# Two attentions over 4,096 tokens, each followed by a top-2 mixture of experts: half of the rows that the router reads are normalized and stored in the attention stages

### What does this kernel compute?

```python
# x: (2, 2048, 512) f32, 16 heads of 32, 12 experts of width 64, top 2, capacity 427
def _layernorm(x, eps=1e-05):
    m = jnp.mean(x, axis=-1, keepdims=True); v = jnp.var(x, axis=-1, keepdims=True)
    return (x - m) / jnp.sqrt(v + eps)

x = x + attn_a(_layernorm(x))   # causal, ALiBi bias, scores capped by 30*tanh(s/30), 2 sequences of 2048
x = x + ffn(_layernorm(x))      # the mixture of experts
x = x + attn_b(_layernorm(x))   # 2 positions per sequence (l = 2), causal over those two
x = x + ffn(_layernorm(x))      # the same experts again

def ffn(x):                     # T = 4096 rows
    logits = x @ gate_w.T
    rw, sel = top_k(softmax(logits), 2); rw = rw / rw.sum(-1)
    # per expert: the first cap = 427 of its rows, in order
    # out[tok] += rw * (silu(xs @ w1.T * (xs @ w3.T)) @ w2.T)
```

### What does the change do?

The array of normalized rows, from which the experts gather, now gets its first half (the 2,048 rows of the first sequence, steps 0 to 3 of routing) from the attention stages. In attention A each output tile of the first sequence is measured, normalized in place once its raw row is stored, and stored a second time; the schedule puts the two operations where its model of VectorE is emptiest. In attention B the first row tile of each pair is measured by VectorE, GpSimd takes the inverse root, ScalarE normalizes it (with scale and shift) into a tile of its own, and it is stored. Routing loads the steps 0 to 3 ready, straight into the buffer that TensorE transposes from, and measures, normalizes and stores the steps 4 to 7 only; the loads of both kinds alternate, and the constants no longer stand ahead of the first transpose. VectorE's choice of experts for step i now follows the normalization of step i + 4, where it was that of step i + 3.

```diff
+    for y in range(NT):
+        out_at = done("output", *outputs[y], 0) + 1
+        for steps, first_free, last_free, time in ((measure_step, out_at + 1, out_at + 3, 1.1),
+                                                   (normal_step, out_at + 5, out_at + 8, 0.55)):
+            choice = range(max(steps[-1], first_free), last_free + 1)
+            steps.append(min(choice, key=lambda u: (dve_busy[u], u)))
+            dve_busy[steps[-1]] += time
+    assert all(m + 1 < n for m, n in zip(measure_step[2 * NT:], normal_step[2 * NT:]))
+    xn_step = [step + 2 for step in normal_step[2 * NT:]]
...
+            def store_xn(y):
+                b, t = shown[y]
+                sp.wait_ge(xn_done, place(y) + 1)
+                sp.dma_start(xn_rows[b, t], rows[:, place(y) % RX, :]).then_inc(row_stored[place(y) % RX], 16)
...
+                    if y < NT and xn_step[y] == u:
+                        store_xn(y)
+                    if (xn_step[y] + 4 if y < NT else done_at[output_no(y)] + 4) == u and y + RX < len(shown):
                         load_row(place(y + RX))
...
-                dve.wait_ge(row_loaded[n % RX], loads_of(n))
+                if n < len(tiles):
+                    dve.wait_ge(row_loaded[n % RX], loads_of(n))
+                else:
+                    dve.wait_ge(shared_taken, output_no(n - len(tiles)) + 1)
...
             def normalise(n):
                 dve.wait_ge(rstd_done, n + 1)
+                if n >= len(tiles):
+                    dve.wait_ge(row_stored[n % RX], 16 * (shown_before(n - len(tiles)) + 1))
                 nc.vector.tensor_scalar(rows[:, n % RX, :], rows[:, n % RX, :], mv[:, n % RX, 0:1],
                                         rstd[:, n % RX:n % RX + 1], ALU.subtract, ALU.mult).then_inc(xn_done, 1)
...
+    READY = STEPS // 2
...
+            def load_xn(i):
+                if i >= RB:
+                    sp.wait_ge(turned, (i - RB + 1) * J)
+                sp.dma_start(xn[:, i % RB], steps_of(xn_d)[i]).then_inc(xn_loaded[i % RB], 16)
+
+            sp.dma_start(ident[:], w["ident"]).then_inc(ident_in, 16)
+            load_xn(0)
+            for dst, src in ((gate[:], w["gate_wide"].rearrange("(c p) e -> p c e", p=P)), (quarters[:], w["quarters"]),
                              (before_f[:], w["before"]), (expert_no[:], w["expert_no"]), (lane_no[:], w["lane_no"]),
                              (tile_no[:], w["tile_no"]), (slot_f[:], w["slot_no"]), (spare_row[:], w["spare_row"]),
                              (segment[:], w["segment"])):
                 sp.dma_start(dst, src).then_inc(consts_in, 16)
-            for i in range(1, RB):
-                load_x(i)
+            load_xn(1)
+            load_x(READY)
+            load_xn(2)
+            load_x(READY + 1)
+            load_xn(3)
+            load_x(READY + 2)
             sp.wait_ge(sets, 3)
             sp.dma_start(spare_of(xn_d), zero).then_inc(cleared, 16)
             if parts is None:
                 sp.dma_start(spare_of(xbuf), zero).then_inc(cleared, 16)
             else:
                 sp.dma_start(parts["rows"][NOWHERE:NOWHERE + 1, :], zero[0:1, 0, :]).then_inc(cleared, 16)
-            for i in range(STEPS):
-                sp.wait_ge(xn_done, (i + 1) * J)
+            for i in range(READY, STEPS):
+                sp.wait_ge(xn_done, (own(i) + 1) * J)
                 sp.dma_start(steps_of(xn_d)[i], xn[:, i % RB]).then_inc(xn_stored[i % RB], 16)
                 if i + RB < STEPS:
                     load_x(i + RB)
-                if i + RB == STEPS - 1:
+                if i == READY + 1:
                     sp.dma_start(w13[:], w["w13T"].rearrange("e (c p) f -> p e c f", p=P)).then_inc(weights_in, 16)
...
-            measure(0)
-            for i in range(STEPS):
+            measure(READY)
+            dve.wait_ge(consts_in, 9 * 16)
+            dve.wait_ge(sets, 2)
+            nc.vector.tensor_copy(slot_no[:], slot_f[:]).then_inc(casts, 1)
+            nc.vector.tensor_copy(before[:], before_f[:]).then_inc(casts, 1)
+            for i in range(READY, STEPS):
                 if i + 1 < STEPS:
                     measure(i + 1)
                 normalise(i)
-                if i >= 3:
-                    choose(i - 3)
-            for i in range(STEPS - 3, STEPS):
+                choose(own(i))
+            for i in range(STEPS - READY, STEPS):
                 choose(i)
...
-            pe.wait_ge(consts_in, 10 * 16)
+            pe.wait_ge(ident_in, 16)
 
             def turn(i):
                 for j in range(J):
-                    pe.wait_ge(xn_done, i * J + j + 1)
+                    if i < READY:
+                        pe.wait_ge(xn_loaded[i % RB], (i // RB + 1) * 16)
+                    else:
+                        pe.wait_ge(xn_done, own(i) * J + j + 1)
...
+                sp.wait_ge(out_xn_done, i + 1)
+                sp.dma_start(xn_rows[i][:, 0, :], out_xn[:, i % 2, :]).then_inc(out_xn_stored[i % 2], 16)
...
+            for i in range(NT + 2):
+                if i < NT:
+                    pool.wait_ge(var_done, i + 1)
+                    if i:
+                        pool.wait_ge(xn_done, 2 * i)
+                    nc.gpsimd.tensor_tensor(rstd[:], veps[:], half[:], ALU.pow).then_inc(rstd_done, 1)
                 if i + GB < NT:
                     gather(i + GB)
+                if i >= 2:
+                    r = i - 2
+                    pool.wait_ge(out_var_done, r + 1)
+                    if r >= 2:
+                        pool.wait_ge(out_xn_done, r - 1)
+                    nc.gpsimd.tensor_tensor(out_rstd[:, r % 2:r % 2 + 1], out_veps[:, r % 2:r % 2 + 1], half[:, 0:1],
+                                            ALU.pow).then_inc(out_rstd_done, 1)
...
+            def normalise_out(i):
+                if i >= 2:
+                    act.wait_ge(out_xn_stored[i % 2], i // 2 * 16)
+                act.wait_ge(out_shift_done, i + 1)
+                nc.scalar.activation(out_xn[:, i % 2, :], total[:, i % 2, 0, :], ACT.Identity,
+                                     bias=out_shift[:, i % 2:i % 2 + 1], scale=out_rstd[:, i % 2:i % 2 + 1]
+                                     ).then_inc(out_xn_done, 1)
...
+                if i:
+                    normalise_out(i - 1)
...
+                    dve.wait_ge(out_xn_done, i - 1)
...
+            def measure_out(i):
+                dve.wait_ge(first_done, i + 1)
+                nc.vector.bn_stats(out_stats[:], total[:, i % 2, 0, :]).then_inc(out_stats_done, 1)
+                dve.wait_ge(out_stats_done, i + 1)
+                nc.vector.bn_aggr(out_mv[:, i % 2, :], out_stats[:]).then_inc(out_mv_done, 1)
+                dve.wait_ge(out_mv_done, i + 1)
+                nc.vector.tensor_scalar(out_veps[:, i % 2:i % 2 + 1], out_mv[:, i % 2, 1:2], EPS, None, ALU.add
+                                        ).then_inc(out_var_done, 1)
+
+            def shift_out(i):
+                dve.wait_ge(out_rstd_done, i + 1)
+                nc.vector.scalar_tensor_tensor(out_shift[:, i % 2:i % 2 + 1], out_mv[:, i % 2, 0:1], -1.0,
+                                               out_rstd[:, i % 2:i % 2 + 1], ALU.mult, ALU.mult
+                                               ).then_inc(out_shift_done, 1)
...
+                if 0 <= i - 1 < NT:
+                    shift_out(i - 1)
...
                     if i + 1 < NT:
                         turn_x(i + 1, 2)
+                    measure_out(i)
```

More of the change, by code:

```diff
@@ L75, in wait_alone, with attention_a @@
     eng.sem_inc(passed, 1)
-def attention_a(nc, x, x_out, w):
+def attention_a(nc, x, x_out, xn_out, w):
     QUAD = QW // P
@@ L326, in attention_a @@
         o_rows = x_out.rearrange("(b t p) d -> b t p d", b=B, p=P)
+        xn_rows = xn_out.rearrange("(b t p) d -> b t p d", b=B, p=P)
         turn_no = lambda n: number[("turn", *tiles[n], 0)]
@@ L331, in attention_a @@
         loads_of = lambda r: (r // RX + 1) * 16
-        shown_before = lambda y: sum(place(k) % RX == place(y) % RX for k in range(y))
+        shown_before = lambda y: sum(2 if k < NT else 1 for k in range(y) if place(k) % RX == place(y) % RX)
         v_stored_by = lambda i, n: 16 * len(range(i, n + 1, 2))
@@ L462, in _ @@
                         store_row(y)
-                    if done_at[output_no(y)] + 4 == u and y + RX < len(shown):
+                    if y < NT and xn_step[y] == u:
+                        store_xn(y)
+                    if (xn_step[y] + 4 if y < NT else done_at[output_no(y)] + 4) == u and y + RX < len(shown):
                         load_row(place(y + RX))
@@ L495, in _ @@
             for i in range(RX):
-                sp.wait_ge(row_stored[i], 16 * sum(place(y) % RX == i for y in range(len(shown))))
+                sp.wait_ge(row_stored[i], 16 * sum(2 if y < NT else 1 for y in range(len(shown)) if place(y) % RX == i))
         @block.gpsimd
@@ L502, in _ @@
             pool.wait_ge(sets, 2)
-            for n in range(len(tiles)):
```

(65 more changed lines are left out.)

### Where does the old version spend its time?

One profiled execution on the slowest core, in us unless ns is written; L12 is line 12 of the kernel. 1 busy time (PEld: TensorE's weight loads), 2 busy tenths in 40 slices (PEclk: granted clock), 3 DMA queues, 4 the chain that ended last, 5 costly groups with the idle time before them and its releaser, 6 DMA issues. The chain is left out here.

```text
span 2096.9 us, 28460 instructions
## 1 busy us (share of the span) xinstructions
PE 1762.3 (84%) x11008; PEld 911.2 (43%) x11008; DVE 1462.1 (70%) x2256; ACT 1261.4 (60%) x1083; POOL 293.0 (14%) x285
## 2 busy tenths in 40 slices
PE   6889899899978898898999966599479999565994
PEld 4444334333323333333343334354158888442541
DVE  5778988788787888787879868622278887475221
ACT  5579898698899898898989833143121111131441
POOL 0100000000000000000000001142133321112774
PEclk9999999999999999999999987778679999876886
DMA  8333425325324343343344438454544442493785
GB/s 289 135 136 104 178 89 188 134 78 192 130 77 136 113 161 120 116 151 121 123 154 126 143 117 289 132 175 136 182 146 122 140 129 73 161 283 101 153 134 73
DMA packets 166232, 300.95 MB, mean 144 GB/s; under 512 B 15121, under 2 KB 74897, under 8 KB 156882
## 3 DMA queue, kind: packets, MB, share of 16 engines
q1 hardware_dynamic: 147154, 249.31, 35.5%
q0 software_dynamic: 18944, 49.82, 10.3%
HBM read 194.55 MB, written 104.53 MB: 143 GB/s over the span
## 5 line engine op out<-in xcount | busy, mean ns | idle before, releaser
L549 ACT ACTIVATE aa_probs<-aa_ps_scores 128x2048 f32<-128x2048 f32 (+1 forms) x320 | 519.5, 1624 | 159.5 <-PE aa_ps_scores L835 154.4
L555 ACT ACTIVATE aa_probs<-aa_probs 128x2048 f32<-128x2048 f32 (+1 forms) x320 | 527.9, 1650 | 0.0
L694 DVE TENSOR_TENSOR aa_total<-aa_total,aa_probs 128x2048 f32<-128x2048 f32 (+3 forms) x256 | 487.5, 1904 | 54.9 <-ACT aa_probs L555 46.7
L831 PE MATMUL aa_ps_scores<-aa_qk 32*128 32x512 f32 (+3 forms) x2560 | 328.7, 583 | 77.1 <-ACT aa_probs L549 75.4
L853 PE MATMUL aa_ps_context<-aa_probs,aa_v 128*32 128x512 f32 (+3 forms) x2560 | 301.2, 542 | 9.7 <-DVE aa_probs L675 9.6
L831 PEld LDWEIGHTS aa_ps_scores<-aa_qk 32*128 32x128 f32 x2560 | 101.5, 186 | 239.1 <-ACT aa_probs L549 176.0
L766 PE MATMUL aa_ps_shared<-aa_xT_hi,aa_w_hi 128*128 128x512 f32 x256 | 117.4, 459 | 16.9 <-DVE aa_xT_lo L631 13.5
L853 PEld LDWEIGHTS aa_ps_context<-aa_probs,aa_v 128*32 128x32 f32 x2560 | 50.8, 108 | 185.4 <-issue 126.6
L1301 DVE SCALAR_TENSOR_TENSOR f_z<-f_ps_hidden,f_up 64x448 f32<-64x448 f32 x24 | 14.8, 616 | 165.8 <-ACT f_up L1143 165.8
L1421 PE MATMUL f_ps_result<-f_w,f_hid 64*112 64x512 f32 x192 | 105.8, 677 | 19.8 <-ACT f_res L1157 13.3
L675 DVE TENSOR_TENSOR aa_probs<-aa_probs,aa_until 128x512 f32<-128x512 f32 x128 | 87.2, 681 | 49.2 <-ACT aa_probs L555 49.2
(11 more groups left out here) (205 smaller groups left out, 2857.1 us busy)
## 6 DMA issues: line engine op xcount, KB each, us to landing
aa_xT_hi<-turned_rows_hi SPq DMA_DIRECT2D x28, 1024.0 KB, 4.9
aa_xT_lo<-turned_rows_lo SPq DMA_DIRECT2D x28, 1024.0 KB, 7.0
aa_rows<-in_x SPq DMA_DIRECT2D x64, 256.0 KB, 3.3
xn<-f_xn SPq DMA_DIRECT2D x16, 1024.0 KB, 6.7
parts<-f_res SPq DMA_DIRECT2D x12, 896.0 KB, 4.7
values<-aa_v_out SPq DMA_DIRECT2D x32, 256.0 KB, 2.2
turned_rows_hi<-aa_xT_hi SPq DMA_DIRECT2D x8, 1024.0 KB, 4.4
turned_rows_lo<-aa_xT_lo SPq DMA_DIRECT2D x8, 1024.0 KB, 7.8
```

What stands on the lines that cost most here:

```text
L549: nc.scalar.activation(probs[:, u % RP, :, left:], ps_s[:, :, left:], ACT.Tanh, scale=1.0 / (SQRT_HD * CAPPED)).then_inc(tanh_done, 1)
L555: nc.scalar.activation(at, at, ACT.Exp, scale=CAPPED).then_inc(exp_done, 1)
L694: nc.vector.tensor_tensor(acc[:, :, left:], before[:, :, left:], probs[:, u % RP, :, left:], ALU.add).then_inc(summed, 1)
L831: nc.tensor.matmul(ps_s[:, h, left:], qk[rows_h, 1, keys], qk[rows_h, 0, queries], start=True, stop=False)
```

### How long did it take before?

| | before |
|---|---|
| time, median of 3 runs | 2084.23 us |
| lowest and highest | 2080.06, 2095.37 us |
| the profiled execution, its own time | 2098.72 us |
| its span in the trace | 2096.9 us |
| PE busy | 1762.3 us (84%) |
| DVE busy | 1462.1 us (70%) |
| ACT busy | 1261.4 us (60%) |
| POOL busy | 293.0 us (14%) |
| HBM read, written | 194.55 MB, 104.53 MB |
| mean granted clock of TensorE | 0.915 |

### What happened to the run time?

The kernel now needs 1.5% less time.

The changed kernel took 2054.26 us, median of 4 runs (2045.52 to 2058.6), against 2082.47 us for the kernel before in the same comparison; the ratio is 0.9852, 95% interval 0.9814 to 0.989. By the ratio that is 31 us less, with 23 to 39 us in the interval; the two medians lie 28 us apart.

A forecast was written before the change was run, and what follows sets the result against it. In routing VectorE was taken to have most to do, with DMA queues full too; after the change TensorE takes over. 2084 - 28 (both routings) + 4 (attention A) + 4 (attention B) = 2064 us, range 2046 to 2088 us.

The forecast's parts named there:

- The change removes 19.6 us of VectorE and 4 of 16 MB from each routing: Each routing: half of measuring and normalizing, 16 times 680 ns and 16 times 544 ns, and 4 MB of row traffic go.
- TensorE takes over; its pace of 40 to 48 us for eight steps leaves 10 to 17 us for one routing, I take 14: Routing: TensorE's 256 matmuls then set the length, 48 us, or 40 us without gaps; 28 us saved over both routings.
- The ready rows were said to land after about 10 us: Routing of f2: ready rows land about 10 us after the first load's issue at 1811.8 us and need no measuring.
- the last step was said to begin at 1874 us before: Routing of f2: the last of eight steps begins near 1857 to 1864 us, against about 1874 before.
- Attention A costs 4 us, attention B 4 us: Attentions: A's 22 us of added VectorE work mostly hidden by buffers, 4 us; B's late hand-overs, 4 us.
- The estimate of 0.6 us of ScalarE per tile of attention B: Attention B: added work per tile is about 1 us of VectorE and 0.6 us of ScalarE.
- VectorE's fixed order could put 22 and 16 us on the path, for 2102 us: Attentions: no VectorE slack, 38 us added, routing gives back only 20 us; chance 0.11 for slower by over 1%.
- The sum: Whole kernel: 2084 us, less 28 for both routings, plus 4 for each attention, gives 2064 us.

### Why was the prediction right, and where it was too small?

The forecast of 2064 us and its range of 2046 to 2088 us held the 2054.26 us measured, and the direction was right. Its account of what sets the length of routing was right only in part, so that the number came near owes something to a range 42 us wide.

**The main cause.** The kernel became 1.5% faster (ratio 0.9852, interval 0.9814 to 0.989) because each routing, the stretch at the head of an expert stage, got shorter: from 76.1 to 54.0 us and from 75.8 to 58.0 us between the two traces. Routing, eight steps of 512 rows each, was held by two things of nearly the same length, VectorE's work, most of it measuring and normalizing (54.6 of 76.1 us busy, with TensorE waiting for its rows) and the transfers (DMA share 0.90 to 0.94), and the change cut both: VectorE's busy time to 34.8 us, the bytes from 21.0 to 16.6 MB. Runs show that neither alone would have given all of it. With four stores of 1 MB taken from the old routing, and all of VectorE's work left, the two routings lost 6.7 and 4.9 us against the same kernel with the stores. With the changed kernel's VectorE work done twice, its routings went back up by 13.0 and 9.2 us and the ratio to the kernel before to 0.9948; with 4 MB of traffic put back instead they went up by 9.8 and 10.5 us and the ratio to 0.9937. Either one put back costs 20 and 18 us of the 31 (by the intervals some 9 us either way), so their prices must not be added. The copies that put the traffic back read as well as write, so 18 us may be too much for the stores. The lengths of the two routings together say the same from the other end. They are 146.7 us with the attentions' new work and the old routing, 135.1 us when only the stores go (11.6 us less), 132.3 us when only VectorE's work goes and the traffic stays up (by those copies; 14.4 us less), and 112.0 us when both go: 34.7 us less, where the two alone make 26.0 us.

The trace shows why the two hang together. Three steps of raw rows fit into the buffers, so the load of each further one waits until VectorE has normalized the step that holds its buffer. In the routing of f2 before, the chain of work that ended last went through four loads of raw rows (6.5, 10.1, 8.3 and 8.4 us) with VectorE's measuring and normalizing between them; after the change it had two (13.9 and 11.1 us). When only the stores were gone, or VectorE's work was doubled, one load of raw rows was left in it and VectorE's steps followed one another; with 4 MB of traffic put back its two loads took 16.6 and 17.3 us. No run gave the raw rows a fourth buffer, so how much of the gain is the fewer waits for a free buffer is open.

**"The change removes 19.6 us of VectorE and 4 of 16 MB from each routing": right.** VectorE's busy time fell by 19.8 us in the routing of f1.

**"TensorE takes over; its pace of 40 to 48 us for eight steps leaves 10 to 17 us for one routing, I take 14": too small, and only half right in its reason.** The two routings gave 22.1 and 17.8 us against the trace of before. Against a kernel that had the attentions' new work and the old routing (73.7 and 73.0 us) they gave 19.7 and 15.0 us, so some 3 us each are a difference between executions and not the change's. TensorE's eight steps followed one another every 5.2 us in f1 and every 5.9 us in f2, as the forecast 5 to 6 us, but a pace of TensorE's own that was only in part. In the 40 us behind its first transpose it was busy for 33.5 us in f1 and 28.1 us in f2; a step whose rows were ready took 3.8 us when the granted clock was 1.00, and the rest was waiting. In the routing of f2 it waited 16.8 us for loads of ready rows (11.3 us of that for the first ones) and 5.8 us for VectorE's rows, where it had waited 34.9 us for those. VectorE itself waited 24.7 us for raw rows, at a DMA share of 0.98. So in f2 the transfers took over, with VectorE close behind; in f1, where TensorE was busiest, the put-back of VectorE's work and of the traffic each still lengthened the routing (by 13.0 and 9.8 us), and how far TensorE would have held it alone was not tried.

Two sizes were off besides. The ready rows were said to land after about 10 us, and TensorE's first transpose came 6.2 and 6.3 us after the start. And the last step was said to begin at 1874 us before, 62 us into the routing, which is about when its rows were normalized; TensorE began it 65.8 and 65.5 us into the two routings. After the change it began 42.7 and 47.8 us into them (forecast: 45 to 52), so 23.1 and 17.7 us earlier instead of 10 to 17.

The whole routings after the change moved 308 and 312 GB/s, and 333 and 329 GB/s with the traffic put back, all at a DMA share of 0.98 or more; the most that one 8 us window there showed after the change was 396 GB/s. The Trainium skill, "DMA: Bandwidth & Descriptors", section "Bandwidth", gives 435 GB/s as the ceiling of the on-chip fabric, 425 GB/s as measured for one core with 16 MB and 341 GB/s with 1 MB, and about 358 GB/s as the limit for a core whose neighbour streams too. The trace agrees with the figures for one core alone (396 GB/s lies between 341 and 425); the 358 GB/s that the same section calls binding for such transfers was passed here, and the measurement decides.

**"Attention A costs 4 us, attention B 4 us": right that it is hidden, too dear.** With the attentions' new work alone, and routing as before, the ratio was 1.001 (interval 0.9988 to 1.0031). So the cost may be anything from nothing to some 6 us. Attention A grew by 1.8 us and attention B by 1.0 us between the traces before and after, although VectorE's busy time rose by 19.0 us in 510 us of attention A and by 14.3 us in 260 us of attention B. TensorE was as busy as before in the same windows (459.75 against 460.95 us, 253.83 against 252.78 us). How the small cost divides between the attentions was not run apart. The estimate of 0.6 us of ScalarE per tile of attention B was low: its normalization took 0.82 us there.

**"VectorE's fixed order could put 22 and 16 us on the path, for 2102 us": did not happen.** The run with the attentions' work alone excludes it: 38 us would be a ratio of 1.018.

**The sum.** 2084 - 28 + 8 = 2064 us was forecast and 2054.26 us measured. The routings gave some 7 us more than the forecast 28 (35 us against the kernel with the attentions' work), and the attentions cost about 5 us less than the forecast 8, by the traces. The two traces differ by more than that, and no edit explains the rest: the experts of f1 ran at a granted clock of 0.78 in one and 0.81 in the other (151.7 and 147.0 us for the same 384 matmuls), and the two routings with unchanged code lasted 5.2 us less in all when only the attentions' work was added.

**The new order of the start** was no term of the prediction, but it is a rival for the gain: TensorE's first transpose came 6.2 us after the start of f1 instead of 17.6. Alone it does nothing that shows. With the identity first and later waits for the constants, on raw rows, the routings lasted 69.6 and 67.5 us against 67.0 and 68.1 us without (both without the first four stores). And the early start without the saving in VectorE (the run with its work twice) gave 67.0 and 67.2 us, the same again.

### What carries over to other kernels?

A stretch in which the busiest engine and the transfers are both nearly full has to lose both, or most of the gain stays away, as it did here when only one of the two was lowered (11.6 and 14.4 us of 34.7); storing half of the rows where they are made took a fifth of the bytes and over a third of VectorE's time out at once. When one limit of such a stretch is lowered, ask for the new limit among all the others, the DMA share included, and not only the next engine. Look also for a buffer that ties a load to the engine that empties it: such a wait sets the two limits in series. Work of 1 to 1.5 us per tile, put where an engine is about 80% busy with buffers around it, cost less than a tenth of the added busy time here, by the traces (2.8 to 3.2 us for 35 us).

### What did the runs show of the hardware?

The experts of f1, the same 384 matmuls and the same code in every kernel, took 151.7, 147.0 and 140.7 us in three traces (before, after, and of the kernel with the attentions' new work whose old routing leaves its first four stores out). Their granted clock was 0.78, 0.81 and 0.85, a mixture of the two levels of 1.2 and 2.4 GHz. So a stage that the change doesn't touch moved by up to 11 us between single executions, a third of the effect that was to be measured. These are the windows over that stage, one kernel each:

```profile
1348.40:1500.10 151.70, 128.12 (x384) 67.16 (x384) 32.03 (x56) 52.26 (x96) 45.06 (x49) 0.78 0.49 146
```

```profile
1327.70:1474.70 147.00, 123.45 (x384) 64.64 (x384) 32.01 (x56) 51.97 (x96) 45.36 (x48) 0.81 0.51 151
```

```profile
1340.80:1481.50 140.70, 117.04 (x384) 58.12 (x384) 32.05 (x56) 50.56 (x96) 45.18 (x49) 0.85 0.52 157
```

In the new routing the clock also came up. Over the routing of f1 it was 0.72 before and 0.79 after, and in the 16 us from 1277 to 1293 us, with TensorE fed without long waits, it stood at 1.00:

```profile
1253.00:1261.00 8.00, 5.68 (x26) 5.28 (x27) 0.00 (x0) 3.00 (x6) 0.00 (x0) 0.50 0.99 327
...
1277.00:1285.00 8.00, 6.98 (x60) 4.87 (x57) 6.51 (x30) 5.26 (x10) 1.25 (x1) 1.00 0.99 329
1285.00:1293.00 8.00, 7.34 (x62) 5.21 (x62) 7.76 (x47) 5.16 (x10) 1.33 (x1) 1.00 1.05 293
```

It gave back little: the 256 and 257 matmuls of that routing were busy for 36.9 us after and 39.5 us before. The window at 396 GB/s, mostly loads, from the routing of f2 after the change, is this one:

```profile
1809.00:1817.00 8.00, 6.53 (x58) 5.24 (x62) 7.83 (x34) 4.30 (x9) 1.34 (x1) 1.00 1.05 396
```
